# A graph layer with LayerNorm, Gram matrices and row-normalised attention: the head reordered, more transpose buffers in the last batch

## What was changed

In the head the weights are loaded in the order W_O, W_V, W_lang, W_grav. TensorE transposes W_O first and makes the W_O W_V product in four pieces (`vo`), two before the W_lang transposes and two between the pieces of h. The largest value over the partitions is taken by TensorE and VectorE: the column of maxima is spread over 128 columns (`wide`), transposed (`mx`) and reduced. The exponentials of the two scalars move behind the first z pieces. The eight banks are given out by a fixed list.

For the rows, kn gets a second and KT a third buffer, both in the memory of `rows` (the index of the buffer is used so in all batches); the split of a row waits for the transpose of the row two back instead of that of the row before. In the last batch step s splits row s + 2 instead of s + 1, and the sync engine issues the transposes of row s behind the store of row s - 3.

```diff
-            for i in range(2):
-                layernorm(0, i)
-            all_max(0)
-            for i in range(2, T):
-                layernorm(0, i)
-            all_max(1)
+            for i in range(T):
+                layernorm(0, i)
...
+        kn_of = [kn[:, :, :], rows[:, 0, :].bitcast(F16).rearrange("p (a n) -> p a n", a=2)]
+        KT_of = [KT[:, 0, :, :, :], KT[:, 1, :, :, :],
+                 rows[:, 1, :].bitcast(F16).rearrange("p (a j n) -> p a j n", a=2, j=T)]
+        KN = len(KT_of)
...
+        head = pieces("wo", range(KC), (4, 5, 6, 7)) + pieces("vo", (0, 1), (4, 5)) + pieces("mx", (0,), (6,)) + \
+            pieces("w0", range(KC), (0, 1, 2, 3)) + pieces("h", (0, 1), (4, 5)) + pieces("vo", (2,), (6,)) + \
+            pieces("h", (2, 3), (4, 5)) + pieces("vo", (3,), (7,)) + pieces("z", range(KC), (0, 1, 2, 3)) + \
+            pieces("mx", (1,), (7,)) + pieces("h", range(4, T), (4, 5, 6, 7)) + pieces("w1", range(KC), (4, 5, 6, 7)) + \
+            pieces("z", range(KC, 3 * KC), (0, 1, 2, 3) * 2) + pieces("mx", (2,), (4,)) + pieces("z", range(3 * KC, ZT), (0, 1, 2, 3))
...
+            load_w(2)
+            load_w(3)
             load_x0(0)
+            load_w(0)
+            for i in range(1, T // 2):
+                load_x0(i)
+            load_w(1)
...
+                lag = KN if last else 2
+                for s in range(T + lag):
+
+                    if s >= lag:
+                        store(b, s - lag)
                     if s < T:
+                        transposes(s)
+                    if s >= lag:
+                        next_xr(s - lag)
...
-                    if 0 < s < T - 1 and last:
-                        high_row(b, last, s + 1)
+                    if s + 2 < T and last:
+                        high_row(b, last, s + 2)
...
-                if i > 0:
-                    act.wait_ge(kt_ready[(i - 1) % 2], KT_DMA * nth(T // 2, b, (i - 1) // 2))
-                nc.scalar.activation(kn[:, HI, :], masked(L, i), ACT.Copy).then_inc(k_hi, 1)
+                if i > 1:
+                    act.wait_ge(kt_ready[(i - 2) % KN], kt_landed(b, i - 2))
+                nc.scalar.activation(kn_of[i % 2][:, HI, :], masked(L, i), ACT.Copy).then_inc(k_hi, 1)
...
+            def spread_max(w):
+
+                dve.wait_ge(wmax_ready, w + 1)
+                nc.vector.tensor_copy(wide[:, :], wmax[:, w:w + 1].to_broadcast([P, P])).then_inc(wide_ready, 1)
+
+            def all_max(w):
+
+                dve.wait_ge(mx_full, w + 1)
+                nc.vector.tensor_reduce(wall[:, w:w + 1], FIRST["mx", w][0][:, 0:P], AX.X, ALU.max).then_inc(wall_ready, 1)
...
-                        if 0 < s < T - 1 and last:
-                            low_row(b, s + 1)
+                        if s + 2 < T and last:
+                            low_row(b, s + 2)
...
+                if kind == "mx":
+                    pe.wait_ge(wide_ready, k + 1)
+                    transpose(where[:, 0:P], wide[:, :]).then_inc(mx_full, 1)
...
-                    pe.wait_ge(kt_ready[i % 2], KT_DMA * nth(T // 2, b, i // 2))
+                    pe.wait_ge(kt_ready[i % KN], kt_landed(b, i))
```

More of the change, by code:

```diff
@@ L136, in gnn_kernel @@
     assert HALF == 2 and ZT == 2 * T and T % HB == 0 and RAW1_AT < OFF
-    assert (len(order(False)) - T + ZT) % PM == 0 and (T + ZT) % PM == 0
+    assert (len(order(False)) - T + ZT) % PM == 0 and (KC, T) == (4, 8)
     with ExitStack() as ctx:
@@ L148, in gnn_kernel @@
         ring_bank, raw_bank, kv_bank = bank[0:PM], bank[PM:PM + 3], bank[PM + 3]
-        w_bank = bank[PM:PM + KC]
         colT_bank = kv_bank
@@ L186, in gnn_kernel @@
         wmax = sb("wmax", [P, 3])
+        wide = sb("wide", [P, P])
         wall = sb("wall", [P, 3])
@@ L213, in gnn_kernel @@
         consts_ready, ident_ready, adj_ready = sem("consts_ready"), sem("ident_ready"), sem("adj_ready")
-        wmax_ready, wall_ready, wscale_ready = sem("wmax_ready"), sem("wall_ready"), sem("wscale_ready")
+        wmax_ready, wide_ready, mx_full = sem("wmax_ready"), sem("wide_ready"), sem("mx_full")
+        wall_ready, wscale_ready = sem("wall_ready"), sem("wscale_ready")
+        wo_full = sem("wo_full")
         wt_full, wt_hi, wt_lo = sem("wt_full"), sem("wt_hi"), sem("wt_lo")
@@ L233, in gnn_kernel @@
         k_hi, k_split = sem("k_hi"), sem("k_split")
-        kt_ready = [sem(f"kt_ready{i}") for i in range(2)]
+        kt_ready = [sem(f"kt_ready{i}") for i in range(3)]
         kt_begun = sem("kt_begun")
@@ L245, in nth, with kt_landed @@
             return b * per_batch + (i + 1)
+        def kt_landed(b, i):
+            return KT_DMA * nth(len(range(i % KN, T, KN)), b, i // KN)
         def batch_of(kind, b):
@@ L265, in gnn_kernel, with pieces @@
         RING = {last: ring(last) for last in (False, True)}
-        first = [("h", k) for k in range(T // 2)] + [("z", k) for k in range(KC)] + \
-                [("h", k) for k in range(T // 2, T)] + [("z", k) for k in range(KC, ZT)]
-        FIRST = {p: (ring_bank[g % PM], first[g - PM] + (-1,) if g >= PM else None) for g, p in enumerate(first)}
+        def pieces(kind, ks, banks):
+            return [((kind, k), n) for k, n in zip(ks, banks)]
+        head = pieces("wo", range(KC), (4, 5, 6, 7)) + pieces("vo", (0, 1), (4, 5)) + pieces("mx", (0,), (6,)) + \
[3 more added lines that the diff above has]
+            pieces("z", range(KC, 3 * KC), (0, 1, 2, 3) * 2) + pieces("mx", (2,), (4,)) + pieces("z", range(3 * KC, ZT), (0, 1, 2, 3))
+        first = [piece for piece, n in head]
+        FIRST = {}
+        for g, (piece, n) in enumerate(head):
+            held = [p for p, m in head[:g] if m == n]
+            FIRST[piece] = (bank[n], held[-1] if held else None)
+        HEAD_FREED = {"wo": (woT_ready, 0), "vo": (wvo_ready, 0), "mx": (wall_ready, 0), "w0": (wt_lo, 0), "w1": (wt_lo, KC),
+                      "h": (lo_ready["h"], 0), "z": (lo_ready["z"], 0)}
         RAW4 = min(q for q, piece in enumerate(raw_pieces) if piece[1] == 4)
@@ L343, in _, with load_w @@
             sources = (w_lang, w_grav, w_o, w_v)
+            def load_w(i):
+                sp.dma_start(w_raw[i], sources[i].rearrange("(c p) d -> p c d", p=P)).then_inc(w_loaded[i], 16)
+            load_w(2)
+            load_w(3)
             load_x0(0)
-            sp.dma_start(w_raw[0], sources[0].rearrange("(c p) d -> p c d", p=P)).then_inc(w_loaded[0], 16)
+            load_w(0)
+            for i in range(1, T // 2):
+                load_x0(i)
+            load_w(1)
             sp.dma_start(gs[:, 0:1], bass.AP(gate_logit.tensor, 0, [[0, P], [1, 1]])).then_inc(gs_loaded, 16)
             sp.dma_start(gs[:, 1:2], bass.AP(log_sigma.tensor, 0, [[0, P], [1, 1]])).then_inc(gs_loaded, 16)
[L348 to L351, removed]
             sp.dma_start(adjm[:, :, :], adj.rearrange("(t p) m -> p t m", p=P)).then_inc(adj_loaded, 16)
@@ L365, in batch, with transposes, next_xr @@
                             load_xl(b + 1, i + XL)
-                for s in range(T + 2):
-                    if s > 1:
-                        store(b, s - 2)
-                    if s < T:
[L370 to L382, removed]
+                def transposes(i):
+                    for part, split in ((HI, k_hi), (LO, k_split)):
+                        sp.wait_ge(split, nth(T, b, i))
+                        sp.sem_inc(kt_begun, 1)
+                        sp.dma_start_transpose(KT_of[i % KN][:, part, :, :], kn_of[i % 2][:, part, :]).then_inc(kt_ready[i % KN], 16)
+                def next_xr(i):
+                    if i + 2 < T or not last:
+                        sp.wait_ge(stored[i % 2], 16 * nth(T // 2, b, i // 2))
+                        if i + 2 < T:
+                            load_xr(b, i + 2)
+                        else:
+                            load_xr(b + 1, i + 2 - T)
+                lag = KN if last else 2
+                for s in range(T + lag):
+                    if s >= lag:
+                        store(b, s - lag)
+                    if s < T:
+                        transposes(s)
+                    if s >= lag:
+                        next_xr(s - lag)
             with sp.Fori(0, B - 1) as b:
@@ L447, in _ @@
                                         channel_multiplier=1).then_inc(spread_step, 1)
-            all_max(2)
             pool.wait_ge(adj_loaded, 16)
@@ L487, in high_h, with high_weight, copy_wo, copy_vo @@
                 nc.scalar.activation(hn_part(i, HI), xl[:, i % XL, :], ACT.Copy).then_inc(hi_ready["h"], 1)
[L489 to L492, removed]
+            def high_weight(w, k):
                 act.wait_ge(wscale_ready, w + 1)
[L495 to L500, removed]
-            for kind, k in first:
-                if (kind, k) == ("h", 2):
-                    high_weights(0)
-                high(kind, 0, k, FIRST[kind, k][0])
+                act.wait_ge(wt_full, w * KC + k + 1)
```

(91 more changed lines are left out.)

## The program it belongs to

```python
h = relu(layernorm(x, eps=1e-5))
z_l, z_g, v = h @ W_lang.T, h @ W_grav.T, h @ W_V.T        # per batch
zn  = z_l / max(norm(z_l), 1e-8)
A_l = max(zn @ zn.T, 0) * not_eye
d2  = max(sq + sq.T - 2 * z_g @ z_g.T, 0)                  # sq = sum(z_g * z_g)
A_g = exp(-d2 / (2 * exp(log_sigma)**2)) * not_eye
K_l = A_l * adj / max(rowsum(A_l * adj), 1e-8)             # K_g from A_g likewise
K   = w_l * K_l + (1 - w_l) * K_g                          # w_l = sigmoid(gate_logit)
out = x + (K @ v) @ W_O.T
```

## Where the time went without the edit

| | |
|---|---|
| median of 3 runs | 1363.87 us |
| profiled execution | 1363.11 us, span 1361.4 us |
| TensorE matmuls (PE) busy | 1303.4 us, 96% of the span |
| VectorE (DVE) busy | 799.6 us, 59% |
| ScalarE (ACT) busy | 431.3 us, 32% |
| GpSimd (POOL) busy | 114.5 us, 8% |
| DMA moved | 108.56 MB |

### One profiled run, no edit

How to read it: one execution, slowest core, us unless ns; L and a number is a source line. 1 busy time by engine, 2 the same in 40 slices (tenths; PEclk the granted TensorE clock), 3 DMA queues, 4 the chain that set the end, 5 groups by cost and what they waited for, 6 DMA issues and landing times.

```text
span 1361.4 us, 22392 instructions
## 1 busy us (share of the span) xinstructions
PE 1303.4 (96%) x7992; PEld 710.5 (52%) x7992; DVE 799.6 (59%) x2128; ACT 431.3 (32%) x703; POOL 114.5 (8%) x356
## 2 busy tenths in 40 slices
PE   2999999999999999999999999999999999999977
PEld 2555555645546555465555454555554655555532
DVE  4326686267753677356762677536774477634772
ACT  3315232152322432143321533224331333212321
POOL 3203000030001200020000300012000210000000
PEclk7999999999999999999999999999999999999989
DMA  8004134440442414431334413434134322340244
GB/s 324 1 8 94 25 82 86 114 93 16 96 95 79 89 32 106 96 103 39 67 90 126 90 19 80 96 90 94 32 93 106 92 53 63 93 93 1 32 90 111
DMA packets 225444, 108.56 MB, mean 80 GB/s; under 512 B 197680, under 2 KB 197680, under 8 KB 225328
## 3 DMA queue, kind: packets, MB, share of 16 engines
q1 hardware_dynamic: 225328, 106.99, 33.3%
HBM read 41.94 MB, written 16.78 MB: 43 GB/s over the span
## 4 chain that ended last, share of the span: by engine, by line
issue 71%; PE 17%; POOL 7%; DVE 2%; DMA 2%; SPq 1%; ACT 1%; POOLq 1%; ACTq 0%; DVEq 0%
PE bank L867 12%; PE bank L1006 4%; POOL ln L419 2%; DMA KT<-kn 1%; POOL ln L421 1%; POOL nrm L458 1%; POOL ln L424 1%; POOL ln L417 1%; PE bank L854 1%; SPq L373 1%; POOL ln L422 1%; POOL spread L445 0%; DMA tri<-in_L_gnn_W_lang_dram 0%; ACT kn L584 0%; DVE xr L840 0%
## 5 line engine op out<-in xcount | busy, mean ns | idle before, releaser
L867 PE MATMUL bank<-zT 128*128 128x128 f16 (+3 forms) x3456 | 382.3, 273 | 2.6 <-issue 2.6
L1006 PE MATMUL bank<-v,KT 128*128 128x512 f16 x1536 | 347.5, 384 | 14.0 <-DMA KT<-kn 14.0
L867 PE MATMUL bank<-hT,W 128*128 128x512 f16 x1536 | 351.2, 381 | 4.3 <-DVE hT L620 4.3
L867 PEld LDWEIGHTS bank<-zT 128*128 128x128 f16 x3456 | 258.1, 98 | 126.8 <-issue 6.7
L1006 PEld LDWEIGHTS bank<-v,KT 128*128 128x128 f16 x1536 | 151.0, 99 | 192.2 <-issue 23.7
L867 PEld LDWEIGHTS bank<-hT,W 128*128 128x128 f16 x1536 | 150.2, 98 | 174.3 <-issue 7.4
L867 PE MATMUL bank<-W,hT 128*128 128x512 f16 x768 | 175.1, 382 | 0.0
L473 ACT ACTIVATE zT<-bank 128x512 f16<-128x512 f32 x128 | 75.2, 593 | 287.8 <-PE bank L867 287.8
L620 DVE TENSOR_TENSOR zT<-bank,zT 128x512 f16<-128x512 f32 x128 | 88.3, 690 | 128.9 <-ACT zT L473 128.9
L773 DVE SCALAR_TENSOR_TENSOR tri<-bank,col,rows 128x512 f32<-128x512 f32 (+3 forms) x160 | 93.6, 589 | 70.2 <-PE bank L867 69.1
L588 ACT ACTIVATE mask_l<-mask_l,wr 128x1024 f32<-128x1024 f32 x64 | 73.4, 1147 | 165.4 <-DVE wr L725 165.4
(11 more groups left out here) (95 smaller groups left out, 764.1 us busy)
## 6 DMA issues: line engine op xcount, KB each, us to landing
xr<-in_x_dram SPq DMA_DIRECT2D x64, 256.0 KB, 2.8
out_dram<-xr SPq DMA_DIRECT2D x64, 256.0 KB, 2.3
KT<-in_x_dram SPq DMA_DIRECT2D x56, 256.0 KB, 3.6
adjm<-in_adj_dram SPq DMA_DIRECT2D x1, 4096.0 KB, 22.2
v<-in_x_dram SPq DMA_DIRECT2D x4, 512.0 KB, 8.4
KT<-kn SPq DMA_TRANSPOSE x128, 3.2
tri<-in_L_gnn_W_lang_dram SPq DMA_DIRECT2D x1, 1024.0 KB, 5.8
tri<-in_L_gnn_W_grav_dram SPq DMA_DIRECT2D x1, 1024.0 KB, 11.6
```

Of the source, the lines that this page charges most:

```text
L867: last = nc.tensor.matmul(dst, lhs(pl), rhs(pr), start=at == 0, stop=at == n - 1)
L1006: last = nc.tensor.matmul(product_bank(i, last_batch)[:, :], KT[:, i % 2, pl, j, :], v[:, pr, j, :], start=at == 0, stop=at == T * len(PAS ...
```

## Measured

Run time went down by 3.0%.

The changed kernel takes 1323.86 us (median of 4 runs, 1323.19 to 1325.89) against 1363.89 us before (1362.64 to 1365.27); the ratio is 0.9703 with a 95% interval of 0.9687 to 0.9718. The forecast was 1328 us, with a range of 1319 to 1341.

What follows compares the result with a forecast made beforehand. TensorE was taken to bound the kernel between its head and its last batch, leaving only idle or cold time at the ends: 1363.9 - 21 (head) - 16 (last batch) = 1327 us, plus 1 us for misses, so 1328 us, range 1319 to 1341.

Steps and rivals of the forecast that it cites:

- The moved W_O W_V product and W_O transposes: Head: W_O transposes (1.91 us) and product (13.90 us) move into idle time before z, 15.8 us won.
- z was said to start near 30 us and warm: Head: z starts near 30 instead of 32.66 us, giving 2.5 us from the start and 2 us from the cold pace.
- a product that starts cold: Head: the W_O W_V product starts cold near 10 us, its last two quarters lying between pieces of h.
- 1.5 us were taken off: Head: some 1.5 us lost because the W_grav transposes now wait for the banks of h.
- Batch 0 was to give back 2 us: Batch 0: W2 ready earlier, so about 2 us return from the 2.72 us VectorE wait and the cold v piece.
- Head in all: 21 us foreseen: Head: about 19 us from the new order plus about 2 us in batch 0.
- The last batch was put at 16 us: Last batch: second kn and third KT cut the row period from about 9.3 to about 7 us, 16 us less.
- The forecast's own two starts of the last aggregate: Last batch: the last aggregate starts near 1336 instead of 1352.72 us, counted as 16 us less.
- The way to slower that was feared: Seven middle batches: freer transposes collide with loads, 6 us wait each, 42 us, giving 1369 us; chance of slower 0.02.
- the middle batches do not change: Middle batches: they keep their instructions; only idle or cold TensorE time at the two ends can be won.
- the two waits: Last batch: ScalarE idles 7.17 us until the transpose frees kn; the aggregate behind it waits 3.93 us for KT.

## Looking back

### Why the prediction was right

The time was foreseen to 4 us (1328 against 1323.9), and both places, the head and the last batch, hold; several of the steps were off, in size or in reason. The main cause is that TensorE's idle and cold time at the two ends of the kernel is filled: 24.3 us in the head and batch 0, 18.3 us in the last batch, less 2.6 us lost behind the jumps of the loop. With the head changed alone the kernel takes 0.983 of its time before and its last batch still takes 70.76 us; with the row buffers changed alone it takes 0.985 and the last batch 51.55 us.

- The moved W_O W_V product and W_O transposes were put at 15.8 us, which holds. From the second group of z pieces to the diagonal tiles of batch 0 the stretch shrank from 46.56 to 31.19 us, 15.4 us.
- z was said to start near 30 us and warm, behind a product that starts cold: z started at 28.71 us instead of 32.66 and ran 48 matmuls in 10.52 us instead of 12.49. That the product starts cold did not hold in this profile: its first half took 7.10 us, 0.60 us a matmul, the full pace. This is luck: with the same head and the old row buffers the slowest of these matmuls took 1.19 us, the first half 9.16 us, and z started at 30.86 us. The Trainium skill ("TensorE: Matmul & The Clock Gate", Part 1, The HAM clock gate) says that the throttled clock is the default and activity releases it. The traces agree: z of before, behind 4.30 us of idle time, begins at a granted clock of 0.50 (the 1.2 GHz level) and reaches 1.00 while TensorE works; z of the changed kernel, behind a TensorE that was idle for only 1 us since its start at 6.48 us, has 1.00 (the 2.4 GHz level).
- 1.5 us were taken off because the W_grav transposes wait for the banks of h. That term was too large: these transposes took 2.23 us instead of 1.91, and the whole stretch from the end of the first group of z pieces to the second 5.91 us instead of 5.53.
- Batch 0 was to give back 2 us, because the W_O W_V matrix is ready before it. It gave 3.4: the wait for VectorE fell from 2.72 to 0.97 us, and the v piece behind it from 4.45 (cold) to 2.76 us. The term was too small, and its reason is only one of two. Before, GpSimd stood idle for 8.08 us behind the third maximum, between 102.6 and 110.7 us, and made the norms and the LayerNorm of the next batch late; ScalarE, VectorE and then TensorE waited behind them. The wait is also down to 0.97 us with the product back in its late place and the maxima off GpSimd, and to 0.99 us with the early product and the maxima on GpSimd: either is enough. Head in all: 21 us foreseen, 24.3 measured.
- The last batch was put at 16 us, from a row period that falls from 9.3 to about 7 us, bound by VectorE and the store. It gave 18.3 us; VectorE's outputs come 6.55 us apart (1287.54, 1294.09, 1300.64 us), a little quicker than assumed, and the last three aggregates follow each other in 5.2 us, TensorE's own pace. (The forecast's own two starts of the last aggregate, 1336 and 1352.72 us, lie 16.7 us apart, not 16.) At the very end VectorE waits 4.1 us twice for the load of xr, which now comes late; it costs nothing, as the last output then waits another 3.8 us for TensorE.
- The way to slower that was feared, transposes of the middle batches that collide with loads, did not come: TensorE waits for no transpose in the changed kernel. But that the middle batches do not change was wrong, though small: TensorE's waits at and behind the six jumps back of the loop grew from 2.6 to 5.3 us in all. It comes with the head: with the old head and the new row buffers they sum to 3.4 us, with the new head and the old buffers to 6.5.

Inside the head both parts are needed. With the maxima back on GpSimd batch 0 starts at 90.8 us, with the product back behind z at 90.9 us, with both changed at 76.2, and before at 97.1. On GpSimd the maximum takes 9.4 us to the result and another 8.4 us until the next LayerNorm step, so the reordered TensorE runs out of work ahead of h and waits 9.9 us. And with the product last, the third maximum stands in front of batch 0 in TensorE's queue, where it costs 3.4 us of waiting.

Inside the last batch both buffers are needed too, in the new order of splits (row s + 2 in step s). From the first aggregate to the end it takes 63.6 us with one kn, 69.5 us with two KT and the old store order that belongs to them, 52.5 us with both buffers changed, and before 70.8. Each shortage alone closes the same ring of 9.3 us through the program order of VectorE: output of a row, store, transposes (4.65 us in flight), high split, low split, combine, next output. The forecast named the two waits and was right in the sum, but my later estimates for each buffer alone (3 to 5 and 4 to 7 us lost) missed the ring and were far too small: 11.1 and 17.0 us. Not tried: one kn and three KT with the old order of splits (row s + 1 in step s). There the output that the transposes wait for no longer stands behind the split that waits for them, so by the program's order the ring would be shorter, and the second kn may then be worth less.

### What to carry to other kernels

When a kernel is full in the middle, look for work that can start before its turn at the cold ends, and give an engine that holds up two chains (here GpSimd, with the maxima and LayerNorm) only one of them. Count a ring of waits through every engine's program order and not only through buffers: here one of two buffers alone gave 1.3 or 7.2 us and both 18.3, so a test of one at a time would have undervalued this change. After a change ahead of a loop, check the loop's first instructions again, as its stalls may have moved.

### What the runs showed of the hardware that was not expected

**The wait behind a jump moves with what stands ahead of the loop.** TensorE stalls not at the jump but a fixed number of matmuls into the body, and that number goes with the head's program: 40 matmuls in the two kernels with the old head, 34 with the new one (in four runs), 38 with the maxima on GpSimd, 36 with the product behind z. The second run of matmuls starts 2.6 to 3.3 us after the first in all of them, and the matmuls ahead of the stall cover 2.40 us of it where they are 40 and 2.07 us where they are 34. So the fewer matmuls come first, the longer the wait: 0.25 to 0.66 us a jump before, 0.72 to 1.14 us in the changed kernel, though single waits vary by as much (0.37 to 0.92 us with the old head and the new row buffers, 0.50 to 1.27 with the new head and one kn). The Trainium skill ("Runtime: NRT & Kernel Launch", Instruction fetch mechanics) says that a taken branch whose target is not in the pages already held breaks the sequential prefetch, and that the fetch of the target's page then stalls execution. That would fit, if what is already fetched runs first; no run here shows the fetch, and none shifted the loop by instructions alone.

**A change to the maximum on GpSimd and back costs time, the maximum itself hardly any.** Before, the result of the first maximum stood 6.4 us after the request (9.40 to 15.84 us) and GpSimd's next step began 7.5 us later; with the new head and the maxima on GpSimd it was 9.4 and 8.4 us. But the third maximum of the kernel before stood 0.45 us after its request (100.19 to 100.64 us), and the long wait came before the norms:

```profile
100.29 0.35 POOL L432 PARTITION_ALL_REDUCE wall<-wmax  x1 [50.81 <-DVE wmax L654]
...
110.71 1.68 POOL L458 TENSOR_TENSOR nrm<-sq,half_pos 128x8 f32<-128x8 f32 x1 [8.08 <-issue]
```

Ahead of each long wait the trace has an instruction MODIFY_POOL_CONFIG in GpSimd's queue (before: at 8.1 and 35.2 us ahead of the first two maxima, at 15.8 and 102.6 us behind the first and the third), and none ahead of the third maximum. In the changed kernel LayerNorm and the norms have none. So the 6 to 10 us go with that instruction, to and fro, where GpSimd has work waiting (it stands in the later batches too, where GpSimd has none); what it does is not shown. By copy, TensorE transpose and VectorE reduction the maximum takes 2.05 us (9.84 to 11.89 us, with the product behind z), and 3.1 us in the changed kernel, where the transpose stands behind half of the product.

**The cold part of the head varies.** The first half of the product starts at nearly the same moment in five runs (10.75 to 11.05 us) and takes 7.10 us in three of them, the changed kernel among them, 9.16 us with the old row buffers and 8.87 us with the maxima on GpSimd, with the same instructions. In the two slow ones the longest of its matmuls take 1.19 us, twice the usual 0.59, and in the changed kernel 0.67 at the most: up to 2 us between executions that are TensorE's clock, which rises at another moment.
